# Expert tiles: gate and up in fp32 with the weights stationary, fetched for each tile by a copy within SBUF

### What is the reference?

```python
def _L0_ffn_ref(hidden_states, router_w, gate_w, up_w, down_w):
    x = hidden_states.reshape(-1, h)
    routing_weights = jax.nn.softmax((x @ router_w.T).astype(jnp.float32), axis=-1)
    top_k_weights, top_k_index = jax.lax.top_k(routing_weights, TOP_K)
    w_full = jnp.sum(jax.nn.one_hot(top_k_index, E, dtype=x.dtype) * top_k_weights[..., None], axis=1)

    def expert_step(acc, ew):
        gw, uw, dw, w = ew
        hid = jax.nn.silu(x @ gw.T) * (x @ uw.T)
        return (acc + w[:, None] * (hid @ dw.T), None)
    out, _ = jax.lax.scan(expert_step, jnp.zeros_like(x), (gate_w, up_w, down_w, w_full.T))
    return out.reshape(b, s, h)
...
x = _layernorm(x + _L0_ffn_ref(x, ...), axis=-1)
```

### Which lines change?

Gate and up are no longer split. For each tile SyncE, after loading its rows, copies the gate and up weights of the tile's expert ([128, 2, 512] fp32, 512 KB) from `w_all` to `w_now`, both in SBUF, into one of four buffers. TensorE multiplies in fp32 with a 128x128 block of `w_now` stationary and the 128 turned rows moving, four blocks for gate and four for up; the hidden units then lie on the partitions, and down takes `hid` without a transpose, one tile behind. `turn_hid`, `copy_hT` and the second row part go. TensorE reads the column table once in four tiles, for down alone. Each expert's weights have their own load buffers (3 x 8); loads of experts 2 to 7 wait only for the hand-over of the early phases. Transposed weights are copied by ScalarE, up of experts 0 to 2 by VectorE. The table chain comes right after the last half of attention, and SyncE's tile loads wait until all weights are copied. Semaphores and buffers follow; their declarations and three renamed waits are left out here.

```diff
--- before.py
+++ after.py
@@ -226,17 +226,16 @@
         minus_half4 = sb("minus_half4", [P, 4])
         experts_ws = ExitStack()
         own.append(experts_ws)
-        w_all = sb("w_all", [P, 5, NE * F], F32R)
-        wg, wu, wd = (w_all[:, 0, :], w_all[:, 1, :]), (w_all[:, 2, :], w_all[:, 3, :]), w_all[:, 4, :].bitcast(F32)
+        w_all = sb("w_all", [P, 3, NE * F])
+        w_nat += [[sb(f"w_nat{k}{b}", [P, FC, P]) for k in range(3)] for b in range(2, NE)]
         DEPTH = 4
         xs_in = [sb(f"xs_in{q}", [P, WIDE]) for q in range(DEPTH)]
         w_place = [sb(f"w_place{q}", [P, 2]) for q in range(DEPTH)]
         half_x = [sb(f"half_x{q}", [P, D]) for q in range(DEPTH)]
-        xeh = [sb(f"xeh{q}", [P, P], F32R) for q in range(DEPTH)]
-        xel = [sb(f"xel{q}", [P, P], F32R) for q in range(DEPTH)]
+        xeT = [sb(f"xeT{q}", [P, P]) for q in range(DEPTH)]
+        w_now = [sb(f"w_now{q}", [P, 2, F]) for q in range(DEPTH)]
         sg = [sb(f"sg{q}", [P, F]) for q in range(2)]
         hid = [sb(f"hid{q}", [P, F]) for q in range(2)]
-        hT = [sb(f"hT{q}", [P, F]) for q in range(2)]
         y_out = [sb(f"y_out{q}", [P, D]) for q in range(DEPTH)]
         part_i = [sb(f"part_i{q}", [P, 1], I32) for q in range(DEPTH)]
 
...
@@ -315,6 +313,16 @@
             eng.wait_ge(early_done, 5)
         turned = ((bank[2], bank[3], bank[4]), (bank[5], bank[6], bank[1]))
         C0 = D
+
+        def by_dve(x, k):
+
+            return k == 1 and x < 3
+
+        def copied(x, k):
+
+            mine = by_dve(x, k)
+            before_it = [(y, i) for y in range(NE) for i in range(3) if (y, i) <= (x, k) and by_dve(y, i) == mine]
+            return (wn_dve if mine else wn_act), len(before_it)
 
         def wait(eng, s, v):
 
...
@@ -458,18 +460,17 @@
             through_dram(1, 1, 0)
             srcs = [t["L0_ffn_gate_w"], t["L0_ffn_up_w"], t["L0_ffn_down_w"]]
 
-            def load_w(k, e):
-
-                wait(sp, wn_tr, (e - 2) * 3 + k + 1)
-                if k < 2:
-                    src = srcs[k][e:e + 1, :, :].rearrange("e (c f) d -> f (e c) d", c=FC)
-                else:
-                    src = srcs[k][e:e + 1, :, :].rearrange("e h (c f) -> h (e c) f", c=FC)
-                sp.dma_start(w_nat[k][e % 2][:, :, :], src).then_inc(wn_ld[k][e % 2], 16)
+            def load_expert(e):
+
+                for k in range(3):
+                    if k < 2:
+                        src = srcs[k][e:e + 1, :, :].rearrange("e (c f) d -> f (e c) d", c=FC)
+                    else:
+                        src = srcs[k][e:e + 1, :, :].rearrange("e h (c f) -> h (e c) f", c=FC)
+                    sp.dma_start(w_nat[e][k][:, :, :], src).then_inc(wn_ld[e], 16)
 
             for e in range(2):
-                for k in range(3):
-                    load_w(k, e)
+                load_expert(e)
 
             with sp.Fori(1, NPAIR // 2 - 1) as i:
                 through_dram(i * 2, 0, i)
@@ -478,19 +479,23 @@
             through_dram(NPAIR - 1, 1, NPAIR // 2 - 1)
             hand_over(sp)
             for e in range(2, NE):
-                for k in range(3):
-                    load_w(k, e)
+                load_expert(e)
 
             for k in range(2):
                 sp.wait_ge(sc_d[k], 16 * 4 * NPAIR // 2)
             sp.wait_ge(tab, TABN)
+            sp.wait_ge(*copied(2, 1))
+            sp.wait_ge(*copied(NE - 1, 2))
 
             def load_tile(i, q, turn):
 
-                wait(sp, m_lo, i - DEPTH + 1)
+                wait(sp, m_u, i - DEPTH + 1)
+                wait(sp, m_place, i - DEPTH + 1)
                 wait(sp, m_half, i - DEPTH + 1)
                 at = sp.value_load(tile_row[0:1, bass.ds(i, 1)], min_val=0, max_val=PAD_ROW + (NE - 1) * P)
                 sp.dma_start(xs_in[q][:, :], slots[bass.ds(at, P), :]).then_inc(xs_ld[q], 16)
+                col = sp.value_load(tile_col[0:1, bass.ds(i, 1)], min_val=0, max_val=(NE - 1) * F)
+                sp.dma_start(w_now[q][:, :, :], w_all[:, 0:2, bass.ds(col, F)]).then_inc(xs_ld[q], 16)
             tiles(sp, (load_tile, 0))
 
 
...
@@ -948,37 +953,39 @@
             rounds_of_pairs(pe, half)
             hand_over(pe)
 
-            def turn_experts(experts):
-                for e in experts:
-                    for k in range(3):
-                        pe.wait_ge(wn_ld[k][e % 2], e // 2 * 16 + 16)
-                        wait(pe, wn_taken[k], e - 1)
-                        for c in range(FC):
-                            last = pe.transpose(turned[e % 2][k][:, c * P:(c + 1) * P], w_nat[k][e % 2][:, c, :], ident[:, :])
-                        last.then_inc(wn_tr, 1)
-            finish_and_turn(half, turn_experts)
-            turn_experts(range(3, NE))
+            def turn_expert(e):
+
+                pe.wait_ge(wn_ld[e], 48)
+                for k in range(3):
+                    if e >= 2:
+                        pe.wait_ge(*copied(e - 2, k))
+                    for c in range(FC):
+                        last = pe.transpose(turned[e % 2][k][:, c * P:(c + 1) * P], w_nat[e][k][:, c, :], ident[:, :])
+                    last.then_inc(wn_tr, 1)
+            for i in range(1, 4):
+                last_half(half, i)
+                turn_expert(i - 1)
+            for e in range(3, NE):
+                turn_expert(e)
 
 
             pe.wait_ge(tab, TABN)
+            pe.wait_ge(*copied(2, 1))
+            pe.wait_ge(*copied(NE - 1, 2))
 
             def turn_tile(i, q, turn):
-                pe.wait_ge(xs_ld[q], turn * 16 + 16)
-                wait(pe, m_lo, i)
+                pe.wait_ge(xs_ld[q], turn * 32 + 32)
+                wait(pe, m_x, i)
                 pe.transpose(bank[0][:, 0:P], xs_in[q][:, 0:D], ident[:, :]).then_inc(m_tr, 1)
 
             cols = {}
 
 
 
-            def find_first(i, q, turn):
+            def find_cols(i, q, turn):
                 if q == 0:
-                    cols[0] = pe.value_load(tile_col[0:1, bass.ds(i, 1)], min_val=0, max_val=(NE - 1) * F)
-
-            def find_others(i, q, turn):
-                if q == 0:
-                    first = i - 2 if not isinstance(i, int) or i else 0
-                    number = DEPTH + 2 if not isinstance(i, int) or i else DEPTH
+                    first = i - 1 if not isinstance(i, int) or i else 0
+                    number = DEPTH + 1 if not isinstance(i, int) or i else DEPTH
                     _, got = nc.values_load_multi_w_load_instructions(
                         tile_col[0:1, bass.ds(first, number)], engines=[mybir.EngineType.PE], min_val=0, max_val=(NE - 1) * F,
                         skip_runtime_bounds_check_because="the table holds min(expert, NE - 1) * F")
@@ -986,31 +993,23 @@
                         cols[k - number + DEPTH] = got[k]
 
             def gate_up(i, q, turn):
-                mine = w_all[:, 0:4, bass.ds(cols[q], F)]
-                pe.wait_ge(m_lo, i + 1)
-                for w, b, s_, free in ((0, bank[1], m_g, m_sg), (2, bank[2], m_u, m_hid)):
+                pe.wait_ge(m_x, i + 1)
+                for k, b, s_, free in ((0, bank[1], m_g, m_sg), (1, bank[2], m_u, m_hid)):
                     wait(pe, free, i)
-                    for z_, (xx, part) in enumerate(((xeh, 0), (xel, 0), (xeh, 1))):
-                        last = pe.matmul(b[:, :], xx[q][:, :], mine[:, w + part, :], start=(z_ == 0), stop=(z_ == 2))
+                    for c in range(FC):
+                        last = pe.matmul(b[:, c * P:(c + 1) * P], w_now[q][:, k, c * P:(c + 1) * P], xeT[q][:, :], start=True, stop=True)
                     last.then_inc(s_, 1)
 
-            def turn_hid(i, q, turn):
+            def down(i, q, turn):
+                last_one = isinstance(i, int) and i >= NTILE - 1
+                mine = w_all[:, 2:3, bass.ds(cols[q if last_one else (q + 1) % DEPTH - 1], F)]
                 pe.wait_ge(m_hid, i + 1)
-                wait(pe, m_hT, i)
-                for c in range(FC):
-                    last = pe.transpose(bank[3][:, c * P:(c + 1) * P], hid[q % 2][:, c * P:(c + 1) * P], ident[:, :])
-                last.then_inc(m_ht, 1)
-
-            def down(i, q, turn):
-                last_two = isinstance(i, int) and i >= NTILE - 2
-                mine = w_all[:, 4:5, bass.ds(cols[q if last_two else (q + 2) % DEPTH - 2], F)].bitcast(F32)
-                pe.wait_ge(m_hT, i + 1)
                 wait(pe, m_y, i)
                 for c in range(FC):
-                    last = pe.matmul(bank[4][:, 0:D], hT[q % 2][:, c * P:(c + 1) * P], mine[:, 0, c * P:(c + 1) * P],
+                    last = pe.matmul(bank[4][:, 0:D], hid[q % 2][:, c * P:(c + 1) * P], mine[:, 0, c * P:(c + 1) * P],
                                      start=(c == 0), stop=(c == FC - 1))
                 last.then_inc(m_o, 1)
-            tiles(pe, (find_first, 0), (turn_tile, 1), (gate_up, 0), (find_others, 0), (turn_hid, -1), (down, -2))
+            tiles(pe, (turn_tile, 1), (gate_up, 0), (find_cols, 0), (down, -1))
 
```

(85 more changed lines are left out.)

### What did one profiled run look like?

How to read it: one execution, slowest core, us unless ns; L and a number is a source line. 1 busy time by engine, 2 the same in 40 slices (tenths; PEclk the granted TensorE clock), 3 DMA queues, 4 the chain that set the end, 5 groups by cost and what they waited for, 6 DMA issues and landing times.

```text
span 750.7 us, 22145 instructions
## 1 busy us (share of the span) xinstructions
PE 671.5 (89%) x7069; PEld 577.8 (77%) x7070; DVE 471.4 (63%) x1697; ACT 371.6 (50%) x925; POOL 292.4 (39%) x456
## 2 busy tenths in 40 slices
PE   5999999996999999999999998779999999999920
PEld 5999999995777777777777776558888888888820
DVE  3667788876667776777777774664444454444435
ACT  2455555553344555445444543555555555555507
POOL 8456767663002322223222234403333343334333
PEclk9999999997899999999999998799999999999975
DMA  7799992005855455554445430641111111111145
GB/s 203 137 205 200 203 199 53 0 1 127 196 141 121 126 136 136 126 121 119 119 122 132 117 79 31 183 124 45 43 44 42 42 42 42 49 42 42 32 156 198
DMA packets 116617, 80.30 MB, mean 107 GB/s; under 512 B 42072, under 2 KB 105440, under 8 KB 116576
## 3 DMA queue, kind: packets, MB, share of 16 engines
q1 hardware_dynamic: 111072, 68.68, 40.7%
q0 software_dynamic: 4352, 8.99, 4.1%
q10 hardware_dynamic: 1152, 2.10, 0.7%
HBM read 40.06 MB, written 37.57 MB: 103 GB/s over the span
## 4 chain that ended last, share of the span: by engine, by line
PE 76%; DVE 8%; issue 5%; ACT 5%; DMA 3%; SPq 2%; ACTq 0%; POOL 0%; DVEq 0%; POOLq 0%
PE bank L994 14%; PE bank L1010 9%; PE bank L741 6%; PE bank L1001 5%; PE bank L722 3%; PE bank L849 3%; PE bank L848 3%; PE bank L844 3%; PE bank L823 3%; PE bank L860 3%; PE bank L826 2%; PE bank L864 2%; PE bank L767 2%; PE bank L778 2%; ACT f_o L1230 2%
## 5 line engine op out<-in xcount | busy, mean ns | idle before, releaser
L1148 ACT ACTIVATE pT<-bank 128x512 f32<-128x512 f32 x128 | 76.4, 597 | 70.8 <-PE bank L849 66.7
L1403 DVE TENSOR_REDUCE mx<-bank 128x4 f32<-128x512 f32 x128 | 86.3, 687 | 36.8 <-PE bank L826 23.0
L994 PE MATMUL bank<-w_all,xeh 128*128 x288 | 108.8, 419 | 0.0
L330 POOL TENSOR_TENSOR spare_pool<-minus_half 1x1 f32<-1x1 f32 x88 | 16.1, 183 | 207.8 <-DVE y_out L1575 118.4
L645 POOL DMA_INDIRECT parts<-y_out,part_i x72 | 70.8, 983 | 31.8 <-issue 30.5
L1010 PE MATMUL bank<-w_all,hT 128*128 x576 | 76.3, 275 | 0.9 <-DVE y_out L1575 0.9
L848 PE MATMUL bank<-stack 72*128 72x128 bf16 x512 | 73.6, 221 | 0.0
L849 PE MATMUL bank<-nm_T,sel_max 128*128 128x128 bf16 x512 | 73.5, 220 | 0.0
L1010 PEld LDWEIGHTS bank<-w_all,hT 128*128 128x128 f32 x576 | 70.0, 192 | 1.3 <-issue 1.3
L625 POOL DMA_INDIRECT slots<-row,slot_i x64 | 62.7, 979 | 19.5 <-issue 19.2
L1568 DVE TENSOR_TENSOR hid<-sg,bank 128x512 f32<-128x512 f32 x72 | 49.5, 687 | 29.8 <-ACT sg L1217 26.7
(11 more groups left out here) (256 smaller groups left out, 1795.7 us busy)
## 6 DMA issues: line engine op xcount, KB each, us to landing
stack<-scr SPq DMA_DIRECT2D x192, 96.0 KB
slots<-pad_rows SPq DMA_DIRECT2D x8, 2145.0 KB, 28.6
xs_in<-slots SPq DMA_DIRECT2D x72, 65.0 KB, 1.8
y_in<-parts SPq DMA_DIRECT2D x16, 256.0 KB, 5.7
scr<-qk_part SPq DMA_DIRECT2D x16, 192.0 KB, 2.3
scr<-qk_part SPq DMA_DIRECT2D x32, 96.0 KB, 2.4
x_nat<-in_x_dram SPq DMA_DIRECT2D x8, 256.0 KB, 5.5
a_in<-x_nat SPq DMA_DIRECT2D x16, 128.0 KB
```

Source lines behind the costliest of these rows:

```text
L994: last = pe.matmul(b[:, :], xx[q][:, :], mine[:, w + part, :], start=(z_ == 0), stop=(z_ == 2))
L1148: nc.scalar.activation(pT[j][:, g, :], bank[4 + g % 2][:, :], ACT.Exp, scale=HD ** -0.5).then_inc(p_r, 1)
L1403: nc.vector.tensor_reduce(mx[j][:, HG * g:HG * g + HG], bank[2 + g % 2][:, :].rearrange("p (h k) -> p h k", h=HG), AX_X, ALU.max).then_inc ...
```

### How fast was the old version?

| | before |
|---|---|
| median of 3 runs | 752.55 us (751.57 to 753.20) |
| the profiled execution | 752.55 us, its span 750.7 us |
| TensorE busy over the span | 671.5 us, 89% (granted clock 0.959 on average) |
| VectorE, ScalarE, GpSimd busy | 63%, 50%, 39% |
| transposes of expert weights | 470.9 to 496.9 us |
| first product of the tile loop | 499.65 us |
| result of the last tile written by VectorE | 719.70 us |
| `xs_in<-slots`, 65 KB: median from issue to landing | 1.8 us |
| expert weights, 256 KB a load: median to landing | 4.7 (gate), 4.9 (up), 5.0 us (down) |
| `y_in<-parts`, 256 KB: median to landing | 5.7 us |

### What was predicted before the run?

The prediction took TensorE to bound the tile loop: -21 us of tile work, -6 of register loads and -3 around the loop made -30, or 722; 5 us of waits gave 727, 8 times in 10 within 713 to 748.

### Did it help?

Run time went up by 1.4%.

The kernel became slower: 763.32 us in the median (761.45 to 763.68, four runs) against 752.06 for the kernel before on the same chip, a ratio of 1.0145 with a 95% interval of 1.0128 to 1.0163. The profiled execution took 763.68 us, its span 761.9 instead of 750.7: 11.2 us more.

What follows compares the result with a forecast made beforehand.

Steps and rivals of the forecast that it cites:

- a loop bound by TensorE that would become 27 us shorter: Tile loop, 72 tiles on TensorE: 21 us less from products and dropped transposes, 6 us less from register loads.
- 3 us gained around it: Around the loop: expert loads not waiting for buffers, an earlier table and a drain one tile shorter save 3 us.
- 5 us of waits: Tile loop: 5 us added for waits, as fetch latency was thought tight, moving the forecast from 722 to 727 us.
- the price of SyncE: Tile loop: about 1 us from finished table to first issue, so two fetches cost SyncE some 2 us a tile.
- the cycle of four buffers: Tile loop: a buffer is back after about 10.5 us, which at four buffers allows 2.6 us a tile.
- The gain in products: Tile loop: eight fp32 products at 1.6 us add 0.14 a tile, dropped hidden transposes save 0.43; net -21 us.
- The other term: Tile loop: one group of TensorE's register loads in four tiles goes, half of 0.18 us a tile, saving 6 us.
- The bytes fit: Tile loop: fetching 512 KB a tile needs about 250 GB/s; expert loads reached 302, so bandwidth suffices, barely.
- The rival that the prediction named: Tile loop: copy within SBUF at some 200 GB/s, 3.2 us a tile, DMA-bound, about 765 us; chance of slower 0.12.

### Why was the prediction wrong?

It forecast 727 us, from a loop bound by TensorE that would become 27 us shorter, 3 us gained around it and 5 us of waits. The kernel took 763.3 instead of 752.1. Of the 36 us between forecast and result some 28 lie in the loop and some 8 outside it, nearly all of these ahead of it; of the 28, 19 are SyncE's and 9 come from a gain of TensorE that was smaller than forecast.

**The main cause is SyncE's serial work in the loop.** For each tile SyncE reads two registers from the table and issues two transfers, one thing after the other, and that takes 3.08 us; before the change a tile took 3.0 us, set by TensorE. With only the column's register load and its address work taken away, and the same 512 KB copied in the same shape from a fixed place, the kernel took 742.6 us instead of 763.3, and the loop 207 us instead of 226, at TensorE's pace. With the copy left out as well it took 204.5 us. With half of the products of gate and up left out, and SyncE's work kept, the loop still took 221.5 us. So neither TensorE nor the bytes set the pace.

**The step that failed** was the price of SyncE. The prediction took 1 us for a fetch, from the one gap between the finished table and the first issue, and made 2 us of it for a tile; measured are 1.1 to 1.4 us from the rows' issue to the copy's and 1.6 back to the next rows, or 2.2 where a turn of four ends, 3.08 a tile on average. It also used the number as latency only, in the cycle of four buffers, and did not set it beside the 2.6 us a tile that it hoped for. At 2 us the comparison would have shown no limit, at 3.08 it shows one: the price itself is what failed. A serial queue that needs more than the pace is a floor, however many buffers stand ahead of it: while the first four buffers were still free the issues already came 2.8 to 2.9 us apart.

The two issues are only 0.98 us of it. The rest are the register loads, each 0.4 to 0.7 us in the chain of waits, with address work and waits behind them; the column's cost 1.0 us a tile, as the run without it shows. The Trainium skill ("DMA: Bandwidth & Descriptors", section "Latency and other measured facts") gives about 600 ns as the floor of a tensor load and says that the compiler unrolls four by default to spread it. The trace does not agree that this is a floor: the 72 loads of the column took 0.27 to 0.74 us, 0.54 in the median, and those of the row 0.28 in the median.

**The gain in products was mis-sized.** Eight fp32 products were put at 1.60 us, from 0.8 for down's four; they took 1.78, and down's four 0.89, so gate and up became 0.32 us a tile dearer and not 0.14. Nearly all of the 0.93 us that the trace showed from down to the next tile was the products, and the transpose of the rows was almost hidden there; now it shows with 0.11 ahead of the first product. A tile of TensorE went from 2.82 to 2.78 us: 3 us for 72 tiles instead of 21. The other term was put too low: of the 0.18 us a tile between the bare tile and the pace, put down to TensorE's register loads, the prediction gave back half, 6 us. Where SyncE isn't in the way nearly all of it goes (the pace is 2.79 to 2.82 us a tile), some 10 to 12 us; why, where one group of loads is left, the runs don't show. With both, TensorE's side of the change is worth 13 to 16 us in the loop, half of what was forecast: the loop took 220 us before, 207 with the copy from a fixed place and 204.5 without the copy.

**The start came out the other way.** For the start and the end of the loop together a gain of 3 us was forecast; the first product came 5.7 us later. The table chain was indeed sooner by 7 us, but nothing waited for the table any longer: SyncE waited 8.5 us for ScalarE's copies of the weights, and the first product for the first copies within SBUF. Put ahead of the weight copy of expert 2 on VectorE, the chain made TensorE stand still for 5 us, and after that its granted clock was 0.50 from 487 to 493 us, the lower of two levels. With that copy put ahead of the chain the waits came to 3.1 us, the clock stayed at 1.00, the first product came 4.4 us sooner and the time was 759.4 us. The rest, 1.2 us against the kernel before, is the first tiles' serial issues and landings: 8.0 us from the first issue to the first product instead of 4.6. With the copy within SBUF left out it was 3.7.

**What held.** The bytes fit: 212 GB/s with the DMA engines 60% busy; a copy, put at perhaps 4 us, landed in 3.1 at the median. The rival that the prediction named, a loop bound by the copy's bandwidth at 765 us, has nearly the right time by the wrong cause: with the copy left out entirely the pace was 2.79 us a tile, and with the same bytes from a fixed place 2.82.

What stays open: no kernel was run that reads the columns for less and still copies the right weights, so whether the 742.6 us can be had with the right weights is not shown; nor is how the 1.0 us of a register load divides between the load and the address work.

### What carries over to other kernels?

Where a change gives an engine that only issues transfers more to do for each tile, add up its own serial time, with the register loads, from the start of one issue to the start of the next and not only the issue slices, and set it beside the pace that the compute engine shall have; buffers hide latency, never a rate. An estimated time for matrix products is best read from start to start across a stretch in which nothing else is hidden. And when a chain of work is moved ahead, look at what stood in its place on that engine and who waits for it, and look at TensorE's granted clock after the wait.

### What did the runs show of the hardware that was not expected?

- A copy within SBUF of 512 KB for each tile, at 230 GB/s of total traffic, slowed TensorE by only 0.03 us a tile (2.82 against 2.79 without it). With SyncE as the limit, at 212 GB/s, one copy landed in 3.1 us at the median.
- Issuing 512 KB in 256 runs of 2 KB took 0.63 us of SyncE, 65 KB in 128 rows 0.35; reading one register from SBUF and using it as an address cost about 1.0, more than either.
- An fp32 product of 128 x 128 with 128 columns took 0.22 us (1.78 for eight); an fp32r product with 512 columns, four times the multiplications, took 0.24 (1.46 for six).
- After a stand-still of 4 to 5 us in the transposes of the expert weights TensorE's granted clock was 0.50, the lower of its two levels, for 3 to 6 us, in all four traces with VectorE's copy behind the table chain; where the waits were 0.7 to 1.5 us long it stayed at 1.00.
